# A vision tower with product-key experts: VectorE's and ScalarE's order in the second stage

## The edit

Two engines get another order; every operation stays, with its operands and semaphores. On VectorE the normaliser moves ahead of pair sums 1 and 2, the best pairs ahead of pair sum 0; pick 1 comes ahead of the experts' silu and pick 3 and the rest ahead of the result; the split of the transposed features moves from the start of an even iteration to the end of the odd one before it. On ScalarE the function that took one head's exponential and its scaling together becomes two, called alternately; `norm_f`, which writes `hf`, moves from the end of the iteration to behind the first exponential; the fourth head's scaling now stands ahead of the up copies and the copy of the similarities. TensorE's own sequence is the same, with the coefficients' transposes behind the expert product.

```diff
--- before.py
+++ after.py
@@ -1307,23 +1307,20 @@
 
                 for t in range(-1, NB + 1):
                     now, c = 0 <= t < NB, t + 2
+                    if t == -1:
+                        expert_silu(0)
                     if now:
                         top_keys(dve, t)
                         top_pairs(dve, t)
-                    if t % 2 == 0 and t // 2 + 1 < NP:
-                        split_hfT(dve, t // 2 + 1)
-                    if t == -1:
-                        expert_silu(0)
-                    if now:
-                        pair_sums(t, 0)
                         best_pairs(dve, t)
                         relative(dve, t)
-                        pair_sums(t, 1)
+                        pair_sums(t, 0)
                     if c - 1 < 2 * NP:
                         mlp_a(c - 1)
                     if now:
+                        normaliser(t)
+                        pair_sums(t, 1)
                         pair_sums(t, 2)
-                        normaliser(t)
                     if t >= 1:
                         weights(t - 1)
                     if now:
@@ -1332,21 +1329,21 @@
                         mlp_b(c - 1)
                     if now:
                         pick(t, 0)
+                        pick(t, 1)
+                    if t + 5 < NB:
+                        stats(dve, t + 5)
                     if c < 2 * NP:
                         expert_silu(c)
                     if now:
-                        pick(t, 1)
-                    if t + 5 < NB:
-                        stats(dve, t + 5)
-                    if now:
                         pick(t, 2)
+                        pick(t, 3)
+                        rest_of(t)
                     if t + 5 < NB:
                         aggregate_f(dve, t + 5)
                     if t >= 1:
                         result(t - 1)
-                    if now:
-                        pick(t, 3)
-                        rest_of(t)
+                    if t % 2 and (t + 3) // 2 < NP:
+                        split_hfT(dve, (t + 3) // 2)
                     if t == NB - 1:
                         add_last(t, 0)
                         add_last(t, 1)
@@ -1384,12 +1381,15 @@
                         act.wait_ge(q["z_ready"], t)
                     act.activation(erel[:, :, :], rel[:, :, :], ACT.Exp).then_inc(q["erel_ready"], 1)
 
-                def shares(t, n):
+                def exps(t, n):
 
                     act.wait_ge(q["negm_ready"], t + 1)
                     act.wait_ge(q["pair_ready"], PH * t + n + 1)
                     act.activation(epair[:, n, :, :], pair[:, n, :, :], ACT.Exp,
                                    bias=neg_m[:, n:n + 1]).then_inc(q["exp_ready"], 1)
+
+                def shares(t, n):
+
                     act.wait_ge(q["exp_ready"], PH * t + n + 1)
                     act.wait_ge(q["rz_ready"], t + 1)
                     act.activation(epair[:, n, :, :], epair[:, n, :, :], ACT.Copy,
@@ -1407,20 +1407,24 @@
                         norm_f(act, 3)
                     if now:
                         exp_best(t)
+                        exps(t, 0)
+                    if 4 <= t + 4 < NB:
+                        norm_f(act, t + 4)
+                    if now:
+                        exps(t, 1)
                         shares(t, 0)
+                        exps(t, 2)
                         shares(t, 1)
+                        exps(t, 3)
                     if c < 2 * NP:
                         expert_tanh(act, c)
                     if now:
                         shares(t, 2)
+                        shares(t, 3)
                     if c < 2 * NP:
                         ups(c)
                     if 1 <= t + 1 < NB:
                         copy_sims(act, t + 1)
-                    if now:
-                        shares(t, 3)
-                    if 4 <= t + 4 < NB:
-                        norm_f(act, t + 4)
 
             @block.tensor
             def _(pe):
```

## The program it belongs to

```python
q = (hidden_states @ Wq).reshape(b, t, 2, H, RET // 2)
sim = jnp.einsum('btphn,hkpn->pbthk', q, keys)          # 4 heads, 64 keys, two halves
sc, ix = jax.lax.top_k(sim, KPH)                        # KPH = 8
all_sc = (sx[..., :, None] + sy[..., None, :]).reshape(b, t, H, KPH * KPH)
all_ix = (ixx[..., :, None] * NKEYS + ixy[..., None, :]).reshape(b, t, H, KPH * KPH)
scores, pk = jax.lax.top_k(all_sc, KPH)
idx = jnp.take_along_axis(all_ix, pk, axis=-1)
w = jnp.einsum('btd,bthkd->bthk', hidden_states, down_embed[idx])
w = jax.nn.silu(w) * jax.nn.softmax(scores, axis=-1)
experts_states = jnp.einsum('bthk,bthkd->btd', w, up_embed[idx])
mlp = jax.nn.silu(hidden_states @ Wg + bg) * (hidden_states @ Wu + bu) @ Wd + bd
return mlp + experts_states
```

## Baseline

| | before |
|---|---|
| median of 3 runs | 716.98 us |
| profiled execution, its own time | 716.58 us |
| span of the profiled execution | 714.8 us |
| mean granted TensorE clock | 0.955 |
| TensorE busy | 652.1 us (91%) |
| VectorE busy | 578.1 us (81%) |
| ScalarE busy | 418.5 us (59%) |
| GpSimd busy | 254.8 us (36%) |

### One profiled run, no edit

The page is one execution under the profiler, slowest core; times in us unless marked ns, Lnnn a source line. Parts: engine busy times, 40 slices in busy tenths (PEclk is TensorE's granted clock), DMA queues, the critical chain, the costliest instruction groups (busy, mean ns, idle before and its releaser), DMA issues.

```text
span 714.8 us, 16393 instructions
## 1 busy us (share of the span) xinstructions
PE 652.1 (91%) x6168; PEld 582.6 (82%) x6168; DVE 578.1 (81%) x1176; ACT 418.5 (59%) x715; POOL 254.8 (36%) x431
## 2 busy tenths in 40 slices
PE   5799999999999988896898998989899898999967
PEld 4678888888888876796797998979799797989855
DVE  5468888888888986488788796988879798799885
ACT  2244553544535454477686866677766676876662
POOL 1156666566675657003222132321213232010110
PEclk9689999999999999998999999999999999999979
DMA  9581212222122010103332133332323333133330
GB/s 253 168 303 48 91 48 90 61 74 89 46 90 62 34 43 7 40 16 66 82 75 63 27 81 82 82 82 49 71 45 82 81 67 71 25 67 70 74 66 12
DMA packets 25683, 53.29 MB, mean 75 GB/s; under 512 B 3782, under 2 KB 14320, under 8 KB 24928
## 3 DMA queue, kind: packets, MB, share of 16 engines
q1 hardware_dynamic: 19744, 33.56, 15.0%
q0 software_dynamic: 5184, 18.88, 14.0%
q10 hardware_dynamic: 704, 0.19, 0.2%
HBM read 28.87 MB, written 4.85 MB: 47 GB/s over the span
## 4 chain that ended last, share of the span: by engine, by line
DVE 20%; PE 17%; ACT 11%; issue 10%; ACTq 0%; DVEq 0%; POOL 0%; POOLq 0%
DVE pair L1252 6%; ACT epair L1391 5%; PE ps_o L1433 4%; DVE pair L1265 3%; ACT upp L1377 2%; PE ps_s L1446 2%; DVE gate_t L1225 2%; PE ps_s L214 2%; PE ps_s L216 2%; PE ps_s L215 2%; DVE top L335 2%; ACT de_t L291 1%; PE ps_o L1455 1%; DVE silu L1219 1%; PE ps_yl L214 1%
## 5 line engine op out<-in xcount | busy, mean ns | idle before, releaser
L1190 POOL DMA_DIRECT2D coef<-pair x36 | 31.8, 884 | 289.0 <-DVE pair L1265 221.7
L1395 ACT ACTIVATE epair<-epair,rz 128x1024 f32<-128x1024 f32 x76 | 87.6, 1153 | 45.1 <-DVE rz L1244 43.3
L612 POOL TENSOR_TENSOR diag<-nident,mx 112x448 bf16<-112x448 f32 x88 | 85.1, 989 | 32.7 <-DVE mx L706 32.7
L1252 DVE TENSOR_TENSOR pair<-sims 128x1024 f32<-128x1024 f32 x76 | 96.3, 1267 | 0.0
L1391 ACT ACTIVATE epair<-pair,neg_m 128x1024 f32<-128x1024 f32 x76 | 87.0, 1145 | 0.0
L1455 PE MATMUL ps_o<-up,wT 128*128 128x256 f32 x304 | 71.4, 389 | 3.7 <-DVE wT L1296 3.7
L871 ACT ACTIVATE kT<-ps_x,bk 128x112 f32<-128x112 f32 x44 | 13.2, 351 | 102.8 <-PE ps_x L1015 102.8
L1455 PEld LDWEIGHTS ps_o<-up,wT 128*128 128x128 f32 x304 | 59.3, 196 | 13.4 <-DVE wT L1296 4.3
L1433 PE MATMUL ps_o<-wd,hid 128*128 128x256 f32 x304 | 68.9, 380 | 0.7 <-DVE res L1305 0.7
L1265 DVE SCALAR_TENSOR_TENSOR pair<-pair,best,epair 128x1024 f32<-128x1024 f32 x38 | 48.7, 1281 | 19.6 <-ACT epair L1395 19.6
L1433 PEld LDWEIGHTS ps_o<-wd,hid 128*128 128x128 f32 x304 | 56.6, 191 | 7.9 <-issue 1.0
(11 more groups left out here) (145 smaller groups left out, 1877.2 us busy)
## 6 DMA issues: line engine op xcount, KB each, us to landing
coef<-pair POOLq DMA_DIRECT2D x36, 512.0 KB, 4.6
xT<-in_xT SPq DMA_DIRECT2D x22, 336.0 KB, 4.4
xin<-in_x SPq DMA_DIRECT2D x22, 336.0 KB, 4.6
hx<-h_dram SPq DMA_DIRECT2D x19, 128.0 KB, 3.5
hr<-h_dram SPq DMA_DIRECT2D x19, 128.0 KB, 2.0
h_dram<-h SPq DMA_DIRECT2D x21, 111.0 KB
out<-res SPq DMA_DIRECT2D x18, 128.0 KB, 3.5
down<-in_down SPq DMA_DIRECT2D x1, 1024.0 KB, 7.0
```

Of the source, the lines that this page charges most:

```text
L612: pool.tensor_tensor(diag[0:C, heads, :], nident[:, :].unsqueeze(1).to_broadcast([C, HB, C]), mx[:, heads].unsqueeze(2).to_broadcast([C, H ...
L1252: dve.tensor_tensor(pair[:, n, :, :], sims[:, t % 2, 0, n, 0:XR].unsqueeze(2).to_broadcast([128, XR, NK]), sims[:, t % 2, 1, n, :].unsquee ...
L1395: act.activation(epair[:, n, :, :], epair[:, n, :, :], ACT.Copy, scale=rz[:, n:n + 1]).then_inc(q["epair_ready"], 1)
```

## On the chip

Run time went down by 4.1%.

The changed kernel took 687.55 us (median of 4 runs, 686.73 to 688.32) against 717.0 us before: a ratio of 0.9593, 95% interval 0.9574 to 0.9612, or 29.5 us less. The profiled execution took 687.06 us, with a span of 685.2 us.

What follows compares the result with a forecast made beforehand. TensorE was taken to set the second stage's pace. Wait 2.0 us plus clock 0.6 us gave 2.6 us a pair, 21 us over eight pairs, less about 1 us at head and tail: 717 - 20 = 697 us, between 685 and 711.

Steps and rivals of the forecast that it cites:

- The bound: Second stage: TensorE sets the pace, busy 146.8 of 160 us; its transposes' wait for hf, 3.4 us, is most idle time.
- The wait after the change: TensorE's transposes into ps_x: wait for the sims copy about 1.4 us instead of 3.4 us for hf, 2.0 us gained.
- The clock: TensorE's clock: 0.6 us gained per pair of tiles, beside the 2.0 us for the wait.
- The result's new place: VectorE's later result holds back the next products in the shared accumulator; named only as a way to lose, unpriced in the sum.
- The head: Head and tail of the kernel: the orders hardly differ there, so about 1 us comes off the gain.
- The way to the other side: Sims copy behind the last scaling, and later result: 0.5 us lost a tile over 18 tiles, 726 us; slower chance 0.10.

## Looking back

### Why the prediction was right, and which of its terms missed

The forecast was 697 us, between 685 and 711; measured were 687.55 us, near the lower end. The way was right, and the gain of 29.5 us is half as large again as the 20 us forecast.

**The main cause.** The kernel became 29.5 us faster because what ScalarE does late in its iteration no longer comes late by a wait for rz, the reciprocal of the normaliser. In the kernel before ScalarE stood idle for rz for 1.6 to 3.0 us in every tile. Everything that it did later was late by that: above all hf, the normalised tile, for which TensorE's transposes waited 3.4 us per pair of tiles, and behind that wait TensorE ran at a lower clock (0.67 on average up to the next MLP product, against 1.00 in the changed kernel), which cost 1.4 us more. With VectorE's order changed only up to rz (best pairs ahead of pair sum 0, normaliser ahead of pair sums 1 and 2), and ScalarE's order untouched with hf last, the kernel took 683.05 us, a ratio of 0.9543 (0.9493 to 0.9593): the whole gain. With only one exponential moved into the stall it took 700.02 us, a ratio of 0.9766. ScalarE is not idle for much less time in all: in the changed kernel it waits 34.7 us for pair sums where it waited 36.8 us for rz. But in the odd tiles, whose end the transposes wait for, it stands 2.3 us for VectorE instead of 3.9 us, and when it comes to the first scaling it has already done two exponentials and hf, instead of one exponential.

**The bound.** The prediction took TensorE as the pace-setter and the transposes' wait for hf as its one large gap. That wait was real, but only the first of two limits. Behind it lay a loop of VectorE and ScalarE through rz of 20.2 us a tile. With hf alone written sooner the kernel took 702.81 us and each tile 20.2 to 20.3 us, and TensorE waited up to 2.7 us again, now for the copy of the similarities.

**The wait after the change.** The forecast was that the transposes would wait 1.4 us for the copy of the similarities in place of 3.4 us for hf. It is 1.0 us for just that copy; 2.4 us gained instead of 2.0 us. The prediction got this by carrying one pair through the new orders with the durations of before, which had the new places of rz and of the exponentials in it as well as that of hf. How much each part gives was not forecast. With all but hf's move the kernel took 693.85 us, with VectorE's order alone 688.61 us, with ScalarE's alone 688.11 us.

**The clock, the first term that was mis-sized.** The forecast's sum of 2.6 us a pair holds 0.6 us for the clock beside the 2.0 us for the wait, and no run shows that term. What the runs showed in its place is 1.4 us: the stretch behind the transposes fell from 4.7 us at a mean clock of 0.67 to 3.3 us at 1.00, and the clock granted over 340 to 500 us rose from 0.96 to 1.00. An estimate of all that the clock cost before comes near it: a mean clock of 0.96 over 160 us is 6.4 us below the full clock, or 1.7 us in each pair of 42.6 us. With the clock at 1.00 the whole loss came back. This is the largest miss in the pair, about 0.8 us.

**The result's new place, a cost left out of the sum.** The prediction named the later result only as a way to lose, and priced nothing for it in its sum. TensorE's MLP product now waits 0.31 us for it, and the stretch between the experts' product and that MLP product grew from 6.29 to 6.76 us, 0.5 us per pair. It stayed at 6.29 us where the result was left in place. Together: 2.4 + 1.4 - 0.5 = 3.3 us a pair, against the 2.6 us forecast; over the eight pairs from the third tile on 26.2 us, against 21 us. Two gains came out larger than forecast and one cost was missing, so part of the misses cancelled.

The same terms give the pairs of the other kernels, apart from the one with hf alone moved, where the loop sets the pace: take 37.8 us, add the wait of the transposes, 1.4 to 1.5 us where the clock fell, and 0.5 us where the result stands late. That gives 42.6 us for the kernel before and 39.3 us for the changed one, as measured, 39.3 us with ScalarE's order alone (wait 1.5 us, measured 39.3 us) and 38.9 us with VectorE's order changed up to rz (wait 1.1 us, measured 38.8 us).

**The head, the second mis-sized term.** The prediction said that the orders hardly differ at head and tail and took 1 us off. They gave 3.4 us. In the head the first tile starts 2.3 us later (308.65 against 306.31 us), since the split of the transposed features now stands ahead of its top keys and waits 1.3 us for ScalarE, but that tile then takes 16.6 us instead of 21.3 us. In it ScalarE no longer waits 1.6 us for rz, and VectorE's last pick no longer waits 2.3 us for ScalarE. By the start of the third tile the changed kernel is 3.8 us ahead. Behind the start of the last tile it gives 0.4 us back.

**The way to the other side.** The prediction's strongest way to a slower kernel was the copy of the similarities behind the last scaling, and the later result, at 0.5 us a tile. Both are there, the copy as the wait of 1.0 us and the result as the 0.5 us a pair, but the sooner end of ScalarE's iteration outweighs them.

**The rate behind the lower clock.** In the kernel before, part of the work behind the long wait ran at half of the full clock. There the 256-column matmuls follow one another every 0.21 us (213 ns on average from 604.16 to 607.15 us, at a granted clock of 0.50). At a clock of 1.00 they follow every 0.12 us (118 ns on average from 578.56 to 581.16 us of the changed kernel). Both have a weight load between every two matmuls.

### What to carry to other kernels

When an engine waits for the last item of another engine's iteration, look for where that engine itself stood idle earlier: here, moving the item forward left the idle time and soon met the next item (702.81 us), while taking the idle time away moved every item (683.05 us). Make small results that release another engine (here a reduce and a reciprocal, 0.3 us) ahead of long independent work (here two pair sums, 2.3 us). Parts of a change that shorten the same stall don't add up: ScalarE's and VectorE's halves gave 24.9 and 24.4 us alone and 29.5 us together, and a few reordered calls of VectorE's half gave 32.7 us by themselves (against medians of the kernel before that differ by up to 4 us from set to set). Cut another way the parts can seem to add up: hf's move alone gave 10.2 us, and all but hf's move 19.2 us. Neither cut tells the cause by itself; the run that took the stall away and left hf last does.

### What the runs showed of the hardware

In these runs a wait of TensorE cost more than its length when the clock fell behind it (1.4 to 1.5 us more), and the length of the wait alone didn't always tell whether it would. Mean granted clock in the 5 us from the transposes, by the wait ahead of them: 1.0 to 1.9 us, always 1.00 (32 waits in six kernels, the changed one among them); 2.0 to 2.75 us, 0.66 to 0.73 behind eight waits and 1.00 behind four; 2.96 to 3.4 us, always 0.66 to 0.70 (seven waits of the kernel before). Two pairs of the kernel with one exponential in the stall, first the waits and then the stretches behind them:

```profile
467.64 0.66 PE L246 MATMUL ps_x<-ident,hf 128*128 128x128 f32 x4 [2.23 <-ACT hf L328]
...
550.72 0.66 PE L246 MATMUL ps_x<-ident,hf 128*128 128x128 f32 x4 [2.20 <-ACT hf L328]
```

```profile
467.64:472.64 5.00, 5.00 (x29) 5.00 (x30) 4.86 (x20) 0.60 (x1) 3.24 (x6) 0.66 0.95 195
550.72:555.72 5.00, 5.00 (x36) 4.82 (x37) 4.86 (x20) 2.07 (x5) 3.25 (x6) 1.00 0.94 196
```

The waits are alike, 2.23 and 2.20 us, and the work behind them is the same; one ran 29 matmuls in 5 us and the other 36. This shows the price of the clock by itself. Of five pairs of this kernel, all with waits of 2.2 us, three had the lower clock and took 41.5 us from search to search, and two kept 1.00 and took 40.0 us: 1.5 us for the clock alone.

So, by these waits, a forecast for this kernel that shortens the wait from 3.4 us to 1.9 us or less should give back the whole loss of 1.4 us behind it. One that ends between 2.0 and 2.75 us should give back only part: the clock stayed at 1.00 behind four of those twelve waits.
